# Loops of two engines begun one place on, a sum placed behind the masks, and bias columns as one more column of wide products

**Profiler page.** How to read it: one execution, slowest core, us unless ns; L and a number is a source line. 1 busy time by engine, 2 the same in 40 slices (tenths; PEclk the granted TensorE clock), 3 DMA queues, 4 the chain that set the end, 5 groups by cost and what they waited for, 6 DMA issues and landing times.

```text
span 233.1 us, 7968 instructions
## 1 busy us (share of the span) xinstructions
PE 215.6 (93%) x3210; PEld 188.9 (81%) x3210; DVE 168.0 (72%) x460; ACT 116.1 (50%) x291; POOL 68.3 (29%) x96
## 2 busy tenths in 40 slices
PE   7899899996999999999999999999999999769984
PEld 6557778885789988998899888988898889658862
DVE  5794587559826797579857994699469945886673
ACT  2453525265362838274736563665457454823441
POOL 6400160045112460446044514442424341202100
PEclk9999769999799999999999999999999999999999
DMA  6972101240012401250025002410231023200002
GB/s 231 324 181 60 44 3 22 51 111 3 3 28 51 148 0 21 51 154 0 14 51 157 2 7 52 124 42 1 52 104 68 0 47 72 68 3 0 0 3 90
DMA packets 16398, 14.24 MB, mean 61 GB/s; under 512 B 3712, under 2 KB 15872, under 8 KB 16384
## 3 DMA queue, kind: packets, MB, share of 16 engines
q1 hardware_dynamic: 15120, 12.40, 20.0%
q10 hardware_dynamic: 1264, 1.64, 2.1%
HBM read 7.74 MB, written 2.10 MB: 42 GB/s over the span
## 4 chain that ended last, share of the span: by engine, by line
PE 58%; DVE 17%; issue 13%; POOL 5%; ACT 3%; DVEq 1%; POOLq 0%; ACTq 0%
PE bank L923 18%; PE tiled L923 11%; DVE kv L631 7%; PE tiled L987 7%; PE tiled L1027 6%; POOL rstd L304 3%; PE bank L1180 2%; PE tiled L1180 2%; PE tiled L1010 2%; DVE x L730 2%; ACT xn L372 2%; DVE xn_hi L623 2%; PE bank L930 2%; PE bank L1080 1%; POOL xt_lo L295 1%
## 5 line engine op out<-in xcount | busy, mean ns | idle before, releaser
L404 ACT ACTIVATE o_hi<-o_turned 128x256 fp32r<-128x256 f32 x30 | 12.9, 523 | 31.2 <-DVE o_turned L639 31.2
L304 POOL TENSOR_TENSOR rstd<-var_eps,minus_half 128x4 f32<-128x4 f32 (+1 forms) x10 | 9.3, 930 | 59.7 <-DVE var_eps L607 59.7
L385 ACT ACTIVATE q<-tiled 128x512 f32<-128x512 f32 x16 | 9.6, 598 | 34.4 <-PE tiled L987 32.2
L392 ACT ACTIVATE kv<-tiled,head_scale 128x256 f32<-128x256 f32 x64 | 24.4, 511 | 3.4 <-PE tiled L1010 3.4
L295 POOL TENSOR_TENSOR xt_lo<-xn,xn_hi 128x256 fp32r<-128x256 f32 x14 | 18.4, 1339 | 24.9 <-DVE xn_hi L616 24.9
L1027 PE MATMUL tiled<-kv,q 64*32 64x128 f32 x1024 | 18.0, 283 | 4.9 <-issue 2.7
L639 DVE STREAM_TRANSPOSE o_turned<-tiled 128x512 f32<-128x512 f32 x32 | 20.2, 685 | 2.0 <-PE tiled L1027 2.0
L631 DVE TENSOR_TENSOR kv<-tiled,block_mask 128x512 f32<-128x512 f32 x32 | 19.9, 677 | 2.2 <-PE tiled L1010 2.2
L1027 PEld LDWEIGHTS tiled<-kv,q 64*32 64x32 f32 x1024 | 15.5, 110 | 7.3 <-issue 7.1
L381 ACT ACTIVATE k_v<-bank 128x512 f32<-128x512 f32 x24 | 13.9, 601 | 11.1 <-PE bank L923 8.4
L372 ACT ACTIVATE xn<-bank,nbias,rstd 128x256 f32<-128x256 f32 x30 | 14.6, 564 | 8.4 <-DVE nbias L612 8.4
(11 more groups left out here) (270 smaller groups left out, 663.4 us busy)
## 6 DMA issues: line engine op xcount, KB each, us to landing
v_wide<-k_v SPq DMA_DIRECT2D x122, 32.0 KB, 2.0
x_res<-in_x_dram SPq DMA_DIRECT2D x8, 256.0 KB, 3.3
x_in<-in_x_dram SPq DMA_DIRECT2D x8, 256.0 KB, 2.8
out_dram<-y_out SPq DMA_DIRECT2D x7, 256.0 KB, 2.6
wqkv_in<-in_L_conv_w_qkv_dram SPq DMA_DIRECT2D x2, 384.0 KB, 5.9
wqkv_in<-in_L_conv_w_qkv_dram ACTq DMA_DIRECT2D x2, 384.0 KB, 7.0
wout_in<-in_L_conv_w_out_dram SPq DMA_DIRECT2D x8, 64.0 KB, 4.4
wl<-in_L_conv_Wq_dram SPq DMA_DIRECT2D x1, 256.0 KB, 3.5
```

Source lines behind the costliest of these rows:

```text
L304: pool.tensor_tensor(rstd[:, ks, :], var_eps[:, ks, :], minus_half[:, ks, :], ALU.pow).then_inc(rstd_ready, 1)
L392: last = act.activation(kv[axis][:, 1, :, :, :, head // 2, own].rearrange("p t c s e -> p (t c s) e"), tiled[:, axis, 1, :].rearrange("p ( ...
```

**Old kernel.**

| | us |
|---|---|
| median of 3 runs (lowest to highest) | 234.25 (233.47 to 234.93) |
| the profiled execution's own time | 235.34 |
| span of the profiled execution | 233.1 |
| tensor engine (PE) busy | 215.6 (93%) |
| vector engine (DVE) busy | 168.0 (72%) |
| scalar engine (ACT) busy | 116.1 (50%) |
| GpSimd (POOL) busy | 68.3 (29%) |
| share of PE, DVE, issue in the chain that ended last | 58%, 17%, 13% |

**Computes.**

```python
def _L0_conv_ref(x, w_qkv0, w_out0, w_qkv1, w_out1):
    ...   # 16 heads, sequences of 16 tokens
    dots = jnp.einsum('bhie,bhje->bhij', q, k) * d ** (-0.5)
    out = jnp.einsum('bhij,bhje->bhie', dots, v)
    ...
    return oh + ow          # columns with w_qkv0, w_out0; rows with w_qkv1, w_out1

def _L1_conv_ref(x, Wq, bq, Wk, bk, Wv, bv, Wo, bo, sigma):
    ...
    gw = 1.0 / (2.0 * jnp.square(sigma))
    q = jnp.einsum('bhwd,ed->bhwe', x, Wq) + bq
    k = jnp.einsum('bhwd,ed->bhwe', x, Wk) + bk
    v = jnp.einsum('bhwd,ed->bhwe', x, Wv) + bv
    r_qk = jnp.einsum('bhwd,bhkd->bhwk', q, k) - gw[0] * _dist(w, x.dtype)
    r_attn = jax.nn.softmax(r_qk, axis=-1)
    r_out = jnp.einsum('bhwk,bhkd->bhwd', r_attn, v)
    c_qk = jnp.einsum('bhwd,bgwd->bwhg', q, k) - gw[0] * _dist(h, x.dtype)
    c_attn = jax.nn.softmax(c_qk, axis=-1)
    c_out = jnp.einsum('bwhg,bgwd->bhwd', c_attn, v)
    return jnp.einsum('bhwd,ed->bhwe', r_out + c_out, Wo) + bo

x = x + _L0_conv_ref(_gn(x), ...)
x = x + _L1_conv_ref(_gn(x), ...)
```

**Modification.** On the tensor engine the loop's round begins with `queries`: `key_value`, `project_t` and `project_values` stand at its end, for the next batch, and in the written-out batch 0. On the vector engine the round begins with `split_x`, the masks stand at its end, and `final_sum` comes behind them. bk is loaded into column 256 of `wk_in`, so that one wider product gives G and r_col; c1 and s0 come from a second wide product of the repeated bq with `wk_in`, and the vector engine takes c1 from its diagonal. The wait ahead of the first variance counts bk's load as well.

```diff
-            sp.dma_start(wl1[:, 3, :, :], wo.rearrange(...)).then_inc(l1_loaded, 16)
-            for i, vector in enumerate((bq, bk, bv)):
+            sp.dma_start(wk_in[:, :, DIM], bk.rearrange(...), ...).then_inc(qk_loaded, 16)
+            sp.dma_start(wl1[:, 2, :, :], wo.rearrange(...)).then_inc(l1_loaded, 16)
+            for i, vector in enumerate((bq, bv)):
...
@@ vector engine, batch(b, has_prev)
                 if has_prev:
-                    mask_kv(b, 1)
-                    mask_kv(b, 0)
                     split_x(b + 1)
...
                 coefficients(b + 2, BOTH)
-                if has_prev:
-                    final_sum(b - 1)
                 split_x1(b)
                 if not has_prev:
                     low_values_weights()
+                mask_kv(b + 1, 1)
+                mask_kv(b + 1, 0)
+                if has_prev:
+                    final_sum(b - 1)
...
-                const(dve.tensor_copy(r_col[:, :], fold_bank[:, DIM:DIM + CC]))
-                dve.tensor_copy(c1[:, :], fold_bank[:, DIM + CC:DIM + 2 * CC]).then_inc(bias_step, 1)
-                dve.tensor_copy(s0[:, :], fold_bank[:, DIM + 2 * CC:DIM + 2 * CC + 1]).then_inc(bias_step, 1)
+                dve.tensor_copy(s0[:, :], column_bank[:, DIM:DIM + 1]).then_inc(bias_step, 1)
+                const(dve.tensor_tensor(scratch[:, :, 0:P], column_bank[:, 0:DIM].rearrange("p (c n) -> p c n", c=CC),
+                                        ident[:, :].unsqueeze(1).broadcast_to([P, CC, P]), ALU.mult))
+                dve.tensor_reduce(c1[:, :], scratch[:, :, 0:P], AX.X, ALU.add).then_inc(bias_step, 1)
...
@@ tensor engine
+            def fold_columns():
+                pe.wait_ge(bias_step, 2)
+                pe.wait_ge(kv_taken, TILES)
                 for e in range(CC):
-                    pe.matmul(fold_bank[:, DIM + 2 * CC:DIM + 2 * CC + 1], bq_rep[:, e, :], bias_in[:, 1, e:e + 1], ...)
+                    pe.matmul(column_bank[:, 0:DIM + 1], bq_rep[:, e, :], wk_in[:, e, :], start=(e == 0), stop=(e == CC - 1))
...
             def batch(b, has_prev):
-                if has_prev:
-                    key_value(b, 1)
-                    key_value(b, 0)
-                    project_t(b - 1)
-                    project_values(b - 1, 0)
-                    project_values(b - 1, 1)
                 queries(b)
...
+                key_value(b + 1, 1)
+                key_value(b + 1, 0)
+                project_t(b)
+                project_values(b, 0)
+                project_values(b, 1)
...
-                return pe.matmul(fold_bank[:, m * DIM:(m + 1) * DIM], wl1[:, 0, e, m * P:(m + 1) * P], wl1[:, 1, e, :],
+                return pe.matmul(g_bank[m][:, 0:DIM + 1], wl1[:, 0, e, m * P:(m + 1) * P], wk_in[:, e, :],
                                  start=(e == 0), stop=(e == CC - 1))
...
-            pe.wait_ge(qk_loaded, 2 * 16)
+            pe.wait_ge(qk_loaded, 3 * 16)
             group_variance(0, ONLY_X)
...
             group_mean(1, ONLY_X)
-            pe.wait_ge(bias_step, 2)
-            pe.wait_ge(wot_done, 1)
-            fold_columns(0, 0, 1)
+            fold_columns()
+            key_value(0, 0)
             group_variance(1, ONLY_X)
-            key_value(0, 0)
-            fold_columns(1, 1, 0)
-            fold_scalar()
             fold_row()
             batch(0, False)
             with pe.Fori(1, LAST) as b:
                 batch(b, True)

-            key_value(LAST, 1)
-            key_value(LAST, 0)
-            project_t(LAST - 1)
-            project_values(LAST - 1, 0)
-            project_values(LAST - 1, 1)
             queries(LAST)
```

More of the change, by code:

```diff
@@ L57, in build @@
         wout_lo = sb("wout_lo", [P, 2, CC, DIM], FP32R)
-        wl1 = sb("wl1", [P, 4, CC, DIM])
+        wl1 = sb("wl1", [P, 3, CC, DIM])
+        wk_in = sb("wk_in", [P, CC, DIM + 1])
         wo_t = sb("wo_t", [P, CC, DIM])
@@ L63, in build @@
         wvo_lo = sb("wvo_lo", [P, CC, WIDE], FP32R)
-        bias_in = sb("bias_in", [P, 3, CC])
+        bias_in = sb("bias_in", [P, 2, CC])
         bq_rep = sb("bq_rep", [P, CC, P])
@@ L141, in build @@
         t_bank, vp_banks, s_bank, at_bank, pv_bank = bank[1], [bank[0], bank[6]], bank[7], bank[7], bank[7]
-        fold_bank = bank[7]
+        fold_bank, g_bank, column_bank = bank[7], [bank[7], bank[4]], bank[6]
         last_x_bank, last_t_bank, last_vp_banks = [bank[6], bank[3]], [bank[0], bank[2]], [bank[6], bank[7]]
@@ L226, in _ @@
                 sp.dma_start(wqkv_in[:, axis, 0, :], w[0:P, :]).then_inc(w_loaded[axis], 16)
-            sp.dma_start(wl1[:, 3, :, :], wo.rearrange("(c p) n -> p c n", p=P)).then_inc(l1_loaded, 16)
-            for i, vector in enumerate((bq, bk, bv)):
+            sp.dma_start(wk_in[:, :, DIM], bk.rearrange("(c p) -> p c", p=P), allow_slow_non_contiguous=True).then_inc(qk_loaded, 16)
+            sp.dma_start(wl1[:, 2, :, :], wo.rearrange("(c p) n -> p c n", p=P)).then_inc(l1_loaded, 16)
+            for i, vector in enumerate((bq, bv)):
                 sp.dma_start(bias_in[:, i, :], vector.rearrange("(c p) -> p c", p=P), allow_slow_non_contiguous=True).then_inc(bias_loaded, 16)
@@ L359, in _ @@
             act.dma_start(x_in[:, 1, :], x_dram[0, P:TOKENS, :]).then_inc(x_half_loaded, 16)
-            act.dma_start(wl1[:, 1, :, :], wk.rearrange("(c p) n -> p c n", p=P)).then_inc(qk_loaded, 16)
+            act.dma_start(wk_in[:, :, 0:DIM], wk.rearrange("(c p) n -> p c n", p=P)).then_inc(qk_loaded, 16)
             for axis, w in ((1, w_qkv1), (0, w_qkv0)):
                 act.dma_start(wqkv_in[:, axis, 1, :], w[P:DIM, :]).then_inc(w_loaded[axis], 16)
-            act.dma_start(wl1[:, 2, :, :], wv.rearrange("(c p) n -> p c n", p=P)).then_inc(l1_loaded, 16)
+            act.dma_start(wl1[:, 1, :, :], wv.rearrange("(c p) n -> p c n", p=P)).then_inc(l1_loaded, 16)
             def normalise(k, b):
@@ L450, in batch @@
                 if not has_prev:
-                    high_fold(wvo_hi, 3)
+                    high_values_weights()
             def high_q(axis):
@@ L480, in high_out, with high_g, high_values_weights @@
                                wout_in[:, :, :, :].rearrange("p a c n -> p (a c n)"), ACT.Copy).then_inc(w_hi_done, 1)
-            def high_fold(dst, step, src=fold_bank):
-                act.wait_ge(fold_ready, step)
-                act.activation(dst[:, :, 0:DIM], src[:, :].rearrange("p (c n) -> p c n", c=CC), ACT.Copy).then_inc(fold_hi_done, 1)
+            def high_g():
+                act.wait_ge(fold_ready, 1)
+                for c in range(CC):
+                    last = act.activation(g_hi[:, c, :], g_bank[c][:, 0:DIM], ACT.Copy)
+                last.then_inc(fold_hi_done, 1)
+            def high_values_weights():
+                act.wait_ge(fold_ready, 3)
+                act.activation(wvo_hi[:, :, 0:DIM], fold_bank[:, :].rearrange("p (c n) -> p c n", c=CC), ACT.Copy).then_inc(fold_hi_done, 1)
             normalise_first()
@@ L493, in _ @@
             take_kv(0, 1)
-            high_fold(g_hi, 1)
+            high_g()
             place_first()
@@ L756, in low_out, with low_g @@
                                   wout_hi[:, :, :, :].rearrange("p a c n -> p (a c n)").bitcast(FP32), ALU.subtract).then_inc(w_split, 1)
[L758 to L761, removed]
+            def low_g():
+                dve.wait_ge(fold_hi_done, 1)
+                for c in range(CC):
+                    dve.tensor_copy(r_col[:, c:c + 1], g_bank[c][:, DIM:DIM + 1])
+                    last = dve.tensor_tensor(g_lo[:, c, :], g_bank[c][:, 0:DIM], g_hi[:, c, :].bitcast(FP32), ALU.subtract)
+                last.then_inc(fold_split, 1)
             def take_wo():
@@ L778, in low_values_weights @@
                 dve.tensor_copy(wvo_hi[:, :, DIM:WIDE], r_col[:, :].unsqueeze(2).broadcast_to([P, CC, WIDE - DIM])).then_inc(r_split, 1)
-                low_fold(wvo_lo, wvo_hi, 2)
+                dve.wait_ge(fold_hi_done, 2)
+                dve.tensor_tensor(wvo_lo[:, :, 0:DIM], fold_bank[:, :].rearrange("p (c n) -> p c n", c=CC),
+                                  wvo_hi[:, :, 0:DIM].bitcast(FP32), ALU.subtract).then_inc(fold_split, 1)
                 dve.wait_ge(r_split, 1)
@@ L811, in _ @@
             low_qkv(0)
-            low_fold(g_lo, g_hi, 1)
-            dve.wait_ge(bias_loaded, 5 * 16)
+            low_g()
+            dve.wait_ge(bias_loaded, 4 * 16)
             dve.memset(scratch[:, 0, 0:P], 1.0).then_inc(bias_step, 1)
@@ L818, in _ @@
                 dve.tensor_scalar(bq_rep[:, c, :], scratch[:, 0, 0:P], bias_in[:, 0, c:c + 1], None, ALU.mult)
-                last = dve.tensor_scalar(bv2_rep[:, c, :], scratch[:, 0, 0:P], bias_in[:, 2, c:c + 1], 2.0, ALU.mult, ALU.mult)
+                last = dve.tensor_scalar(bv2_rep[:, c, :], scratch[:, 0, 0:P], bias_in[:, 1, c:c + 1], 2.0, ALU.mult, ALU.mult)
             last.then_inc(bias_step, 1)
@@ L844, in _ @@
                 batch(b, True)
-            mask_kv(LAST, 1)
```

(14 more changed lines are left out.)

**Estimate beforehand.** The prediction took the tensor engine as nearly always busy in a loop repeating every 24.0 us. It summed 2.0 (start) - 0.9 (folds) + 1.2 (rounds) = +2.3 us, giving 236.5 us, range 231.5 to 239.5.

**After the run.** Run time went up by 1.2%.

| | before | after |
|---|---|---|
| median of 4 runs, us | 233.86 (233.07 to 234.93) | 236.71 (236.01 to 238.21) |
| ratio, 95% interval | | 1.0119 (1.0061 to 1.0177) |
| the profiled execution's own time, its span, us | 235.34, 233.1 | 236.01, 233.9 |

The changed kernel is 1.2% slower. The two profiled executions lie 0.67 us apart, the medians 2.85: the one of before is 1.48 us over its median, the one of after 0.70 us under its own. So the traces tell where time went, and the ratios by how much. In what follows kernels are compared by their ratio to the kernel before, taken side by side on the same chip; disturbed executions are left out of it, though not out of a median.

A forecast was written before the change was run, and what follows sets the result against it.

The forecast's parts named there:

- a later start: Start: rstd, the first normalisation and everything behind move later by about 2.0 us, all on the path.
- cheaper folds: Before the first queries: two wide products replace eight column products and others; tensor engine saves about 2 us, 0.9 credited.
- slower rounds: Loop: scores take back the queries' gain, -0.1 to +0.4 us a round, say +0.2, 1.2 us for six rounds.
- The direction: Whole kernel: slower, +2.3 us; slower by over 1% 0.46, within 1% 0.34, faster by over 1% 0.20.
- the cause named first: Start: the variance product, at 7.11 us, will wait for bk too, its load behind both w_qkv loads of that queue.
- a term counted as 0: Behind the loop: the tensor engine's code stalls move; counted as 0 us.
- the estimate that bk lands at 9.1 us: Start: bk's load, issued at 2.63 us ahead of Wo's, lands between 8 and 10.4 us, estimated at 9.1.
- the delay through the normalisation alone: Start: bk's landing moves rstd, the first normalisation and everything behind it by about 2.0 us.
- The mechanism: Loop: queries start about 0.4 us sooner; final_sum and x1b leave t's low part no sooner, possibly 0.4 us later.

**Why the prediction came out right, with terms that were not.**

The forecast was 236.5 us, the sum 2.0 (a later start) - 0.9 (cheaper folds) + 1.2 (slower rounds) = +2.3 us; measured were 236.71 us and +2.85 us. The direction and the cause named first were right. That the sum was near is luck: the start cost three times its term, the rounds cost almost nothing, a term counted as 0 gave back about 4 us, and these errors cancelled.

1. **The main cause is the tensor engine's wait for bk at the start.** The forecast said that bk's load, queued behind two weight loads of 384 KB and now waited for ahead of the first variance product, would land late and move the whole kernel. In the trace that product waits 5.25 us for bk. With the load moved ahead of the two, and nothing else, the changed kernel went from 1.2% slower than the kernel before to 1.5% faster (ratio 0.985, 0.977 to 0.993); with only the bias columns changed it was 1.9% slower. This is shown.
2. **Its size was wrong: 2.0 us forecast, 5.8 us in the trace** (first keys and values at 15.35 instead of 9.53 us). The step that failed is the estimate that bk lands at 9.1 us. It landed near 11.6 us, 9.0 us after its issue; in five other kernels that have it in this place it took 7.8 to 8.9 us. It did land between its neighbours, as argued, but the estimate took their landings from the trace before, and Wo came 2.4 us later; in that trace bk's own load, issued 1 us later than now, had landed at 11.0 us. The forecast also led the delay through the normalisation alone. The products of G read bk as well: with the wait put behind the variance product, and bk as late as ever, that product started at 6.85 us and the keys and values, behind G, still only at 14.57 (ratio 1.0007). And the products of G took 3.3 us instead of 2.2, at a granted clock of 0.54; the engine had idled for 4.5 us, but in one kernel without any wait for bk they took 3.2 us at 0.50, so this part is not shown to come of the wait.
3. **The folds: 0.9 us forecast.** In the traces the lag falls from 5.8 to 4.9 us by the first round's queries, so this term held here, though not by the way that was argued: in the kernel before the narrow products and the row behind them, from 26.0 to 30.6 us, ran at a granted clock of 0.50, and in the changed kernel the wide ones ran at 1.00. Its closeness is partly chance: from the first keys and values to those queries it is 45.4 us in the kernel before, 44.4 in the changed one, and 43.1 to 45.0 in the other kernels with the wide folds.
4. **The rounds: a loss of 1.2 us forecast.** The mechanism was right: the queries start 0.55 us sooner in the round, the final sum and GpSimd's x1b (x plus the bias row) stand in the way of the low part of t, the scores wait up to 0.39 us for it and keep 0.07 us of the gain. Made ahead of the low part of x, the low part of t no longer held the scores up, and the round fell by 0.35 us. Its size was not: the round went from 24.02 to 24.06 us. Without the new bias columns the same order of the loops gives 23.92 us and a ratio of 0.994, a gain of 0.6 us in six rounds; the rest is the place of wk_in in memory, which lengthens the round by 0.15 us (with wk_in laid out last, and the same instructions, 23.92 us again). So the loops gain a little, and the folds' new tensor takes that back.
5. **Stalls of the tensor engine: 0 forecast, "move".** They did more. In the first round's queries the kernel before has a stall of 1.78 us for which the profile shows no wait; it went, and in the profiled runs 1.35 us of slow products behind it. Behind the loop 1.0 us of stalls went. Eight more products at the start, nothing else, brought the first one back (1.75 us), so that one hangs on how much code lies ahead of it. The one behind the loop does not hang on that alone: it is 1.36 us in the changed kernel and missing with the same instructions when wk_in is laid out last. The forecast left the stalls out for want of a way to size them, and none is shown here either.

In the traces 5.82 - 0.95 - 3.27 + 0.21 - 1.06 = +0.75 us, by the lags at the first keys and values, the first round's queries, the first and the sixth sum x1 and the last. The medians are 2.2 us further apart than the profiled runs. One part of that may be the slow clock behind the stall, which was in the profile of the kernel before but not in every profile that has the stall; it was not shown that this is all of it.

**What to carry to other kernels.**

A load that joins an early wait must be placed by what is ahead of it in its queue, not by its size: one kilobyte behind two weight loads held the tensor engine for five microseconds, and one moved line won back 2.7% by the ratios (1.6% between the profiled executions). Price such a load by rows of loads of its own size in the same queue. Look at the granted clock of the products behind a wait, and at the same products where there was none. When work is moved in a balanced loop, follow the next consumer: taking 0.3 us from one wait put 0.4 us into the next, until the order behind it was changed as well, which was worth 0.35 us a round.

**What the runs showed of the hardware that was not expected.**

- A stall of 1.5 to 1.8 us of the tensor engine in the first round's queries, for which the profile shows no wait, came and went with the number of products ahead: it was there with the old column folds, gone with eight products fewer, back with eight idle ones added. A stall behind the loop (1.36 us) came and went with the same instructions on that engine.
- The layout of the memory changed the speed of the rounds: with wk_in, which they don't touch, in the middle and the tensors behind it moved, the products of o with wout took 280 to 282 ns each, with it last, or without it, 276 to 279 ns; with it last the instructions were the same.
- With bk early alone, the tensor engine waited only 1.0 us at the start, and yet the products of G behind it took 3.4 us, at a granted clock that had fallen to 0.50. In two kernels without a wait for bk they took 3.4 and 3.2 us as well, against 2.2 in the kernel before; in the first of these (the tensor engine's loop alone begun one place on) the rows of the granted clock show 1.00 all the while.
- A subtraction of 128x512 on the vector engine took 0.69 us with GpSimd idle and 1.11 us beside GpSimd's x1b, which itself took 1.92 us instead of 1.47; beside GpSimd's xt_lo, in the kernel before, it took 0.69 us. In the rounds of the kernel before the cast of 128x256 that met x1b took 0.81 us instead of 0.29.
